# Expert choice: gathers, token copies and preparation of batches moved to earlier places in each engine's order

**Trace summary.** One profiled execution on the slowest core, in us unless ns is written; L12 is line 12 of the kernel. 1 busy time (PEld: TensorE's weight loads), 2 busy tenths in 40 slices (PEclk: granted clock), 3 DMA queues, 4 the chain that ended last, 5 costly groups with the idle time before them and its releaser, 6 DMA issues. The chain is left out here.

```text
span 1873.5 us, 66887 instructions
## 1 busy us (share of the span) xinstructions
PE 1617.2 (86%) x27248; PEld 1256.8 (67%) x27248; DVE 1250.8 (67%) x3277; ACT 1231.8 (66%) x2296; POOL 487.5 (26%) x728
## 2 busy tenths in 40 slices
PE   2999868876776999889997999978789999986998
PEld 2888747762334888657775777744477777775887
DVE  3799657756224676564456787757668888885665
ACT  1899537754223898678874666645467778772888
POOL 2111226662004222178881111122310110103000
PEclk9999869987996999989998999989989999995999
DMA  7200000000001000000000000000010000000000
GB/s 280 51 3 3 2 1 2 2 2 1 3 3 68 3 3 3 2 1 2 2 2 2 2 3 2 2 2 2 22 72 3 3 3 3 3 3 1 16 18 17
DMA packets 18831, 29.05 MB, mean 16 GB/s; under 512 B 11466, under 2 KB 15963, under 8 KB 17380
## 3 DMA queue, kind: packets, MB, share of 16 engines
q1 hardware_dynamic: 18100, 21.96, 3.4%
q10 hardware_dynamic: 432, 2.83, 0.4%
HBM read 22.68 MB, written 2.10 MB: 13 GB/s over the span
## 5 line engine op out<-in xcount | busy, mean ns | idle before, releaser
L356 DVE TENSOR_REDUCE a_mx<-a_s 128x8 f16<-128x1024 f32 x320 | 390.9, 1222 | 155.8 <-PE a_s L672 155.8
L518 ACT ACTIVATE big<-a_s 128x1024 f32<-128x1024 f32 x256 | 263.0, 1027 | 48.8 <-PE a_s L686 45.9
L238 POOL COPY a_vx<-a_v 128x128 f32<-128x128 f32 (+1 forms) x128 | 35.6, 278 | 666.0 <-issue 629.8
L686 PE MATMUL a_s<-negident,a_mx 128*128 128x128 f16 x2560 | 198.4, 221 | 0.0
L686 PEld LDWEIGHTS a_s<-negident,a_mx 128*128 128x128 f16 x2560 | 156.8, 99 | 22.1 <-issue 0.8
L672 PE MATMUL a_s<-a_kst,a_qst 32*128 32x128 f16 x2560 | 128.2, 218 | 34.6 <-ACT big L518 28.2
L1318 POOL TENSOR_TENSOR m_h_lo<-m_h,m_h_hi 128x512 f16<-128x512 f32 x128 | 147.1, 1171 | 41.2 <-PE m_z_ps L1268 32.0
L672 PEld LDWEIGHTS a_s<-a_kst,a_qst 32*128 32x128 f16 x2560 | 73.7, 93 | 104.4 <-issue 81.9
L700 PE MATMUL a_o<-big,a_vx 128*32 128x128 f32 x4096 | 139.2, 277 | 0.0
L524 ACT ACTIVATE a_u<-a_o 128x512 f32<-128x512 f32 x160 | 95.9, 599 | 58.5 <-PE a_o L700 58.5
L1211 DVE SCALAR_TENSOR_TENSOR x_all<-m_z_ps,m_wgt_s,x_all 128x128 f32<-128x128 f32 x256 | 72.2, 344 | 83.3 <-PE m_z_ps L1268 82.6
(11 more groups left out here) (356 smaller groups left out, 5224.8 us busy)
## 6 DMA issues: line engine op xcount, KB each, us to landing
pool<-in_e_w SPq DMA_DIRECT2D x2, 2048.0 KB, 10.1
ctxT<-in_ctxT ACTq DMA_DIRECT2D x1, 2048.0 KB, 9.5
x_all<-in_x SPq DMA_DIRECT2D x4, 512.0 KB, 13.0
pool<-in_m_w SPq DMA_DIRECT2D x2, 1024.0 KB, 6.1
pool<-in_z_wa SPq DMA_DIRECT2D x1, 2048.0 KB, 7.8
pool<-in_z_wb SPq DMA_DIRECT2D x1, 2048.0 KB, 12.3
out<-z_o SPq DMA_DIRECT2D x32, 64.0 KB, 1.6
mats<-in_mats SPq DMA_DIRECT2D x1, 1472.0 KB
```

The source lines that it names most:

```text
L356: dve.tensor_reduce(mx[:, p % 2, :], s_ps[:, pair(p)].rearrange("p i j t -> p (i j) t"), AX.X, ALU.max).then_inc(mx_ready, 1)
L518: act.activation(pr[:, u if NH == 1 else p // 2, pair(p)], s_ps[:, pair(p)], ACT.Exp, scale=scale).then_inc(p_ready, 1)
L686: last = pe.matmul(s_ps[:, i, j, :], mx[:, p % 2, 4 * n + j:4 * n + j + 1].broadcast_to([P, P]), m["negident"][:], start=False, stop=True, ...
```

**Starting point.**

| what | value |
|---|---|
| time, median of 3 runs | 1876.03 us (1875.04 to 1877.84) |
| the profiled execution | 1875.29 us, span 1873.5 us |
| TensorE matmul busy | 1617.2 us (86%) |
| TensorE weight load busy | 1256.8 us (67%) |
| VectorE busy | 1250.8 us (67%) |
| ScalarE busy | 1231.8 us (66%) |
| GpSimd busy | 487.5 us (26%) |
| mean granted TensorE clock | 0.939 of full speed |
| expert products, 265 to 405 us: busy of 140 us | TensorE 124.75, VectorE 97.68, ScalarE 101.38, GpSimd 90.98 us |

**Reference program.**

```python
def _L0_ffn_ref(x, gate_w, w1, w2):
    ...
    k = int(EXPERT_CAP * t / NUM_EXPERTS)
    scores = jnp.einsum('ntd,de->nte', x, gate_w)
    probs = jax.nn.softmax(scores, axis=-1)
    probs = jnp.transpose(probs, (0, 2, 1))
    g, m = jax.lax.top_k(probs, k)
    xin = jax.vmap(lambda xb, mb: xb[mb])(x, m)
    h = jax.nn.gelu(jnp.einsum('nekd,edf->nekf', xin, w1))
    h = jnp.einsum('nekf,efd->nekd', h, w2)
    weighted = g[..., None] * h
    flat_idx = (m + jnp.arange(n, dtype=m.dtype)[:, None, None] * t).reshape(-1)
    out = jnp.zeros((n * t, d), dtype=jnp.float32).at[flat_idx].add(weighted.reshape(-1, d))
    ...
```

**Patch.** Three orders change inside a group, and no instruction is added or removed. TensorE's two gathers for the next group come right behind the up products of experts 3 and 4, ahead of the scatter and the down product. ScalarE copies the gathered tokens right behind Gelu of experts 3 and 4, ahead of `z_high` and of the rounding of the hidden tile. VectorE makes `ready` for batches 2 and 3 both behind `z_low` of expert 0, and `x_low` behind `z_low` of experts 0 and 1 (before: 1 and 2).

```diff
@@ -1589,10 +1589,11 @@
                         ready(g + 1, 1 - u, 1)
                     for e in range(E - 2):
                         z_low(g, u, e)
+                        if more and e == 0:
+                            ready(g + 1, 1 - u, 2)
+                            ready(g + 1, 1 - u, 3)
                         if more and e < 2:
-                            ready(g + 1, 1 - u, 2 + e)
-                        if more and e in (1, 2):
-                            x_low(g + 1, 1 - u, e - 1)
+                            x_low(g + 1, 1 - u, e)
                         if more and e in (3, 4):
                             keep_weights(g + 1, 1 - u, e - 3)
                     if before:
@@ -1639,6 +1640,8 @@
                         act.wait_ge(h_done, n + 1)
                         wait(act, hlo_ready, n - 1)
                         act.activation(h[:, e % 2], h_ps[:, e % 2], ACT.Gelu_apprx_tanh, scale=1.0 / WS).then_inc(h_ready, 1)
+                        if e in (3, 4) and g < last:
+                            keep_tokens(g + 1, 1 - u, e - 3)
                         if e >= 2:
                             z_high(g, u, e - 2)
                         elif g > 0:
@@ -1646,8 +1649,6 @@
                         act.wait_ge(h_ready, n + 1)
                         wait(act, z_done, n - 3)
                         act.activation(h_hi[:, e % 4], h[:, e % 2], ACT.Copy).then_inc(hhi_ready, 1)
-                        if e in (3, 4) and not (isinstance(g, int) and g == last):
-                            keep_tokens(g + 1, 1 - u, e - 3)
                         if e == 6 and g > 0:
                             y_keep(g - 1)
 
@@ -1732,14 +1733,14 @@
                     for e in range(E):
 
                         up(g, u, e)
+                        if more and e in (3, 4):
+                            gather(g + 1, 1 - u, e - 3)
                         if e >= 2:
                             if before and e < 6:
                                 scatter(g - 1, 1 - u, e - 2)
                             down(g, e - 2)
                         elif before:
                             down(g - 1, E - 2 + e)
-                        if more and e in (3, 4):
-                            gather(g + 1, 1 - u, e - 3)
                         if more and e in (5, 6):
                             turn_weights(g + 1, 1 - u, e - 5)
```

**Predicted.** The prediction took TensorE in this stretch to be bound by VectorE's chain. Per group -1.1 + 1.0 + 0.3 = +0.2 us, +1.5 us in seven, from 1876 us, gave 1877.5 us, range 1871 to 1884 us.

**Effect.** The kernel needs nearly the same time, 0.16% less.

The changed kernel took 1873.57 us (median, 1871.52 to 1877.67) against 1876.72 us for the kernel before, run beside it; ratio 0.9984, 95% interval 0.9978 to 0.9991. It is faster by about 3 us, inside the range of the prediction, but "no change that counts" was the forecast, and its sum had the other sign.

The account below looks back on a forecast made before the run.

Parts of the forecast that it names:

- no change that counts: Whole kernel: 1877.5 us predicted; chances same 0.43, faster 0.25, slower 0.32.
- its sum: Expert stage, groups that prepare a next one: -1.1 + 1.0 + 0.3 = +0.2 us a group, +1.5 us in seven.
- What binds the stretch: Expert stage: TensorE's second gather waits for VectorE's subtraction of the first half of the tokens, 1.07 us a group.
- How much earlier the subtraction starts: VectorE: subtraction near 309.8 instead of 310.84 us, second gather near 310.5 instead of 311.57 us; 1.1 us won.
- Why it runs free: GpSimd gets its next hidden tile about 1 us later, so VectorE's last preparation should run largely free.
- What TensorE's order costs: Scatter and down product, before in the shadow of the wait, come behind the gather and cost about 1.0 us.
- the single z buffer: TensorE's following down product waits for copy and low part: about 0.3 us more than up product and scatter cover.
- slower case: VectorE's one-hot tiles stay held by GpSimd: subtraction 0.2 us earlier only, group loses 1.1 us, 1884 us; chance 0.32.
- The faster case: Earlier token copies pull turning of weights and next groups forward, 0.5 us or more a group, 1872 us; chance 0.25.

**Why the prediction missed by a little.**

The changed kernel is 0.16% faster (ratio 0.9984, interval 0.9978 to 0.9991), and the main cause is on VectorE: its preparation of the last batch of the next group runs ahead of the low part of expert 1, and is no longer held by GpSimd. The preparation alone, moved with nothing else, makes a steady group of four batches 1.21 us shorter (16.86 us instead of 18.07 us) and the kernel 0.37% faster (ratio 0.9963, interval 0.9950 to 0.9976). In the full change VectorE's subtraction for the first half of the tokens, and with it TensorE's second gather, starts 1.57 us earlier, of which TensorE's new order takes back 1.12 us. What is left, 0.45 us in each of six steady groups, is 2.7 us.

- **What binds the stretch: right.** The prediction took it that the second gather waits for VectorE's subtraction of the first half of the tokens, which waits for two preparations, one of them held by GpSimd. With GpSimd's subtraction cut from 512 to 32 elements, and VectorE's order untouched, all one-hot tiles took 0.42 us and the group 16.81 us. In fact both preparations were held: in the kernel before, the one ahead (batch 2) took 0.66 us for its normalisation and 1.40 us for its tile, and in the changed kernel it still does (0.66 and 1.39 us). The Trainium skill ("SBUF — State Buffer", section "Who interferes with whom") says that a VectorE tensor_tensor with both inputs in SBUF contends with GpSimd's reads, that the shared ports are an exclusive lock, and that issue order decides which of the two blocks. The trace of the kernel before agrees: behind a GpSimd operation of 1.16 us, begun 0.04 us earlier, the one-hot tile took 1.39 us instead of 0.42 us. In the changed kernel the order of the starts in the profile doesn't tell it: GpSimd's operation began 0.04 us ahead of the tile and was yet the one held (0.92 us instead of 0.62 us).
- **How much earlier the subtraction starts: mis-sized, and this is the step that failed.** Forecast was 1.04 us, measured 1.57 us. The forecast is hardly more than the hold of the one-hot tile (0.98 us). The normalisation ahead of it had been held as well, 0.66 us against 0.34 us, and the low part of expert 1 (0.26 us from its start to the next operation's) no longer stands ahead of the subtraction. These are 1.56 us together. With the preparation moved alone, that low part still stands ahead of the subtraction, which then started 1.31 us earlier. The normalisation's 0.66 us was in the trace of the kernel before. And the prediction's slower case, in which the tile stays held, still moved the subtraction up by 0.2 us; with the tile's 0.98 us that alone makes more than 1.04 us.
- **Why it runs free: the reason given was not needed.** The prediction put it down to ScalarE's earlier token copy, which delays GpSimd's next hidden tile. With the preparation moved and ScalarE's order as before, normalisation and one-hot tile took 0.33 and 0.41 us all the same. VectorE's normalisation begins 0.22 us ahead of GpSimd's weighting of the tile of the batch before (309.47 against 309.69 us), and then GpSimd is held (0.92 us instead of 0.62 us). With gathers and copies moved alone, the one-hot tile was free too (0.42 us), so the later hidden tile can free it; the change just has both.
- **What TensorE's order costs: one term nearly right, one that did not come.** Scatter and down product behind the gather were put at 1.0 us and cost 1.12 us: from the second gather to the next up product it is now 2.09 us, before 0.97 us. Another 0.3 us was forecast for the single z buffer, for which the following down product was to wait. It did not wait in a steady group: the down product of expert 3 starts 1.11 us behind the up product ahead of it in both kernels, with no wait in front. Gathers and copies moved alone brought the gather 0.79 us earlier for that price, and made the group 0.32 us longer (18.39 us) and the kernel slower (ratio 1.0026, interval 1.0017 to 1.0035).
- **The sum:** -1.1 + 1.3 = +0.2 us was forecast, -1.57 + 1.12 = -0.45 us came. Of the 0.65 us between the two, 0.47 us lie in the gain and 0.18 us in the cost. Two terms of more than 1 us nearly cancel, so half a microsecond in one of them turned the sign.
- **The slower case, a one-hot tile that stays held,** did not occur. The faster case was named, with 0.5 us a group, but for another reason: the intervals behind the second gather's are those of before to 0.01 us, so the turning of weights gave nothing.

The parts don't add up. VectorE's new order alone, with the old one of TensorE and ScalarE, costs 0.36 us a group (18.43 us); the gathers and token copies alone cost 0.32 us (18.39 us); together they win 0.45 us. VectorE's new order holds two moves, the earlier preparation and `x_low` (the subtraction for a half of the tokens) one expert earlier. The new place of VectorE's `x_low` ahead of the next expert's low part fits only if the gathers come early: with the old order of TensorE two down products waited 0.75 us each for it. And the early gathers pay only if VectorE's preparation doesn't stand behind a low part that TensorE has just made later. The move of the preparation alone is better by 0.76 us a group than the full change (16.86 against 17.62 us). There the second gather stood in its old place, behind the down product, with no wait in front, so this place cost nothing once VectorE was on time; in the full change it still waits 0.59 us. How the 0.76 us divide among the other moves was not tried. Nor was it tried which share of the 0.32 us is due to the gathers and which to the token copies.

**What to carry to other kernels.**

When an engine waits for a chain on another one, look first at which operations of that chain take longer than their own shortest (here 1.39 against 0.42 us and 0.66 against 0.34 us), and sum all of them, the small ones too. Work moved ahead of a wait is free only where the wait stays; once the wait goes, what stood in its shadow is better left where it was. And try each part of a compound change by itself: here one move by itself is worth 0.37%, and the whole 0.16%.

**What the runs showed of the hardware that was not expected.**

Which engine is held isn't plain from the order of starts. In the changed kernel GpSimd's weighting began at 309.69 us and VectorE's one-hot tile at 309.73 us, while VectorE's normalisation (309.47 to 309.81 us) was still running; the tile took 0.41 us, its shortest, and the weighting 0.92 us instead of 0.62 us. In the kernel before, GpSimd's subtraction began at 309.48 us and the one-hot tile at 309.52 us, again with the normalisation (308.94 to 309.60 us) still running, and there the tile was the one held, 1.39 us. In the first case the normalisation had run free, in the second it had itself been held. Both outcomes repeated in every steady group; what decides between them stays open, and GpSimd's spans are rough.
